# Layer 3 of a four-layer kernel: the convolution of a second chunk moved to VectorE and ScalarE, the maximum cut into 2, 3 and 3 chunks

**Trace summary.** One profiled execution on the slowest core, in us unless ns is written; L12 is line 12 of the kernel. 1 busy time (PEld: TensorE's weight loads), 2 busy tenths in 40 slices (PEclk: granted clock), 3 DMA queues, 4 the chain that ended last, 5 costly groups with the idle time before them and its releaser, 6 DMA issues. The chain is left out here.

```text
span 1408.6 us, 19450 instructions
## 1 busy us (share of the span) xinstructions
PE 1208.6 (86%) x6034; PEld 932.7 (66%) x6034; DVE 996.7 (71%) x1982; ACT 628.7 (45%) x1136; POOL 331.0 (24%) x282
## 2 busy tenths in 40 slices
PE   0889999999999999867268899999965999999985
PEld 0666767676767676645136778888864777777763
DVE  5768696969696878352686875555545689999885
ACT  2124444343535253333164445555542565655552
POOL 3120313232231313030242343333311111111000
PEclk9989999999999999979559999999986999999997
DMA  4321222121212101000202201111024212222100
GB/s 132 120 61 60 60 76 60 61 74 45 90 45 75 60 31 61 30 16 13 73 30 90 90 31 61 60 60 60 1 57 108 67 50 67 75 74 82 34 16 30
DMA packets 55591, 84.07 MB, mean 60 GB/s; under 512 B 13004, under 2 KB 45788, under 8 KB 51188
## 3 DMA queue, kind: packets, MB, share of 16 engines
q1 hardware_dynamic: 48608, 75.12, 17.1%
q10 hardware_dynamic: 6932, 8.30, 1.7%
HBM read 74.75 MB, written 8.65 MB: 59 GB/s over the span
## 5 line engine op out<-in xcount | busy, mean ns | idle before, releaser
L1444 DVE TENSOR_TENSOR hid_lo<-hid,hid_hi 128x512 fp32r<-128x512 f32 x128 | 93.5, 734 | 97.1 <-ACT hid_hi L1346 96.9
L1345 ACT ACTIVATE hid<-bank 128x512 f32<-128x512 f32 x128 | 76.5, 597 | 137.0 <-PE bank L1268 137.0
L1285 PE MATMUL bank<-w2hi,hid_hi 128*128 128x256 f32 x512 | 130.4, 287 | 4.3 <-ACT hid_hi L1346 4.3
L1939 PE MATMUL bank<-hc_part,taps 128*128 128x512 f32 x504 | 134.0, 411 | 0.0
L1285 PE MATMUL bank<-w2lo,hid_hi 128*128 128x256 f32 x512 | 128.8, 284 | 0.0
L413 ACT ACTIVATE hid<-bank 128x512 f32<-128x512 f32 x64 | 38.1, 596 | 191.6 <-PE bank L747 186.2
L747 PE MATMUL bank<-hg_part,wproj 128*128 128x512 f32 x384 | 114.5, 434 | 8.3 <-DVE hg_part L586 5.1
L1939 PEld LDWEIGHTS bank<-hc_part,taps 128*128 128x128 f32 x504 | 94.6, 193 | 23.6 <-issue 3.2
L1285 PEld LDWEIGHTS bank<-w2hi,hid_hi 128*128 128x128 f32 x512 | 98.3, 192 | 15.4 <-ACT hid_hi L1346 7.6
L747 PE MATMUL bank<-du_part,wfc 128*128 128x512 f32 x384 | 105.4, 416 | 1.2 <-DVE mean_r L603 1.2
L747 PE MATMUL bank<-xa_part,w 128*128 128x512 f32 x384 | 100.9, 402 | 4.5 <-DVE xa_part L723 4.2
(11 more groups left out here) (255 smaller groups left out, 2693.2 us busy)
## 6 DMA issues: line engine op xcount, KB each, us to landing
w1raw<-in_L_ffn_w SPq DMA_DIRECT2D x8, 1024.0 KB, 5.3
w2raw<-in_L_ffn_w SPq DMA_DIRECT2D x8, 1024.0 KB, 4.8
w1e<-in_L_ffn_w SPq DMA_DIRECT2D x8, 1024.0 KB, 4.9
w2e<-in_L_ffn_w SPq DMA_DIRECT2D x8, 1024.0 KB, 4.9
places_b<-places SPq DMA_DIRECT2D x32, 256.0 KB, 4.5
xc<-in_xp SPq DMA_DIRECT2D x32, 129.0 KB, 2.2
xu<-in_xp SPq DMA_DIRECT2D x32, 128.0 KB, 2.3
xd<-in_xp SPq DMA_DIRECT2D x32, 128.0 KB, 2.3
```

The costliest lines, as they stand in the source:

```text
L1285: nc.tensor.matmul(sums_of(place, i), hid_hi[:, g % 2, i * P:(i + 1) * P], wpart[:, c, :], start=c == 0 and i % 2 == 0 and wpart is w2hi, ...
L1345: nc.scalar.activation(hid[:, g % 2, :], bank[g % 2][:], ACT.Gelu_apprx_tanh)
L1444: nc.vector.tensor_tensor(hid_lo[:, g % 2, :], hid[:, g % 2, :], hid_hi[:, g % 2, :].bitcast(F32), ALU.subtract).then_inc(lo_ready, 1)
L1939: return nc.tensor.matmul(out, lhsT, rhs, start=start, stop=stop)
```

**Starting point.**

| what | value |
|---|---|
| median of 3 runs | 1413.48 us (1410.28 to 1415.58) |
| profiled execution, own time | 1410.36 us |
| profiled execution, span | 1408.6 us |
| PE busy over the span | 1208.6 us (86%) |
| DVE busy over the span | 996.7 us (71%) |
| ACT busy over the span | 628.7 us (45%) |

**Computes.**

```python
def act_quant(x):
    scale = 127.0 / jnp.clip(jnp.max(jnp.abs(x), axis=-1, keepdims=True), 1e-05)
    return jnp.clip(jnp.round(x * scale), -128, 127) / scale
...
h = bit_linear(x, w1)                                   # 256 -> 1024
h = depthwise_conv1d(h.transpose(0, 2, 1), conv_w, conv_b)
h = h.transpose(0, 2, 1)
h = jax.nn.silu(h)
return bit_linear(h, w2)                                # 1024 -> 256
```

**Change tried.** Chunk 6 joins chunk 7: its convolution no longer runs on TensorE but as `middle_tap` and `outer_taps` (`CV` falls from 7 to 6). The maximum's pieces become chunks 0-1, 2-4 and 5-7 in place of 0-1, 2-5 and 6-7. On VectorE the lower part of the quantized input comes ahead of the result of the pair that ends. On TensorE the second product runs in two halves of four chunks, one ahead of the turning of the input and one behind it.

```diff
--- before.py
+++ after.py
@@ -1553,7 +1553,7 @@
 
         block = ctx.enter_context(nc.Block())
         CONSTS = 1
-        CV = HC - 1
+        CV = HC - 2
         DV = HC - CV
         YCOLS = (E // 2) * D
         PIECES = 4
@@ -1718,7 +1718,7 @@
                     nc.scalar.copy(x3_of(f).rearrange("p o n -> p (o n)"), all_of(x3)).then_inc(kept, 1)
                 if b is not None:
                     gate(b, 4)
-                    upper_hidden(b, 6)
+                    middle_tap(b, 6)
                     gate(b, 5)
                     middle_tap(b, 7)
                 if f is not None:
@@ -1727,7 +1727,7 @@
                         act.wait_ge(xt_done, KD * f + k + 1)
                         nc.scalar.copy(xh_part[:, 0, k, :], bank[6 + k][:]).then_inc(xhi_ready, 1)
                 if b is not None:
-                    gate(b, 6)
+                    gate_outer(b, 6)
                     gate_outer(b, 7)
                 if o is not None:
 
@@ -1840,7 +1840,7 @@
                     nc.vector.tensor_tensor(xh_part[:, 1, k, :], bank[6 + k][:], xh_part[:, 0, k, :].bitcast(F32), ALU.subtract).then_inc(xlo_ready, 1)
 
             HALF = HC // 2
-            PARTS = (slice(0, 2), slice(2, 6), slice(6, HC))
+            PARTS = (slice(0, 2), slice(2, 5), slice(5, HC))
             JOINS = 4
 
             def largest(b, part):
@@ -1922,12 +1922,12 @@
                 back(lower_hidden, 5)
                 front(center_and_scale)
                 front(normalize_and_shift)
-                back(lower_hidden, 6)
                 front(input_scale)
                 front(eight_bit_input)
+                back(outer_taps, 6)
                 back(outer_taps, 7)
+                front(lower_input)
                 tail(result)
-                front(lower_input)
                 back(largest, 1)
                 back(join, 1)
 
@@ -2018,15 +2018,17 @@
                 pe.wait_ge(diag2_ready, b + 1)
                 mm(bank[5][:], ones[:], all_of(diag2), True, True).then_inc(rb2_done, 1)
 
-            def second_product(b):
-                pe.wait_ge(sr_ready, HC * b + HC)
-                for c in range(HC):
+            def second_product(b, half):
+                if half == 0:
+                    pe.wait_ge(sr_ready, HC * b + HC)
+                for c in range(half * HC // 2, (half + 1) * HC // 2):
                     pe.wait_ge(q2_ready, HC * b + c + 1)
                     for i in range(TILES):
 
                         m = mm(bank[4 + i // HT][:, i % HT * D:(i % HT + 1) * D], q2[:, c, i * P:(i + 1) * P], wq2[:, c * D:(c + 1) * D],
                                c == 0 and i % HT == 0, c == HC - 1 and i % HT == HT - 1)
-                m.then_inc(o_done, 1)
+                if half == 1:
+                    m.then_inc(o_done, 1)
 
             def body(o, b, f):
                 def tail(part, *args):
@@ -2050,8 +2052,9 @@
                 tail(turn_largest)
                 for c in range(HC):
                     if c == 6:
-                        tail(second_product)
+                        tail(second_product, 0)
                         front(turn_input)
+                        tail(second_product, 1)
                     if c < CV:
                         back(convolve, c)
                     if c + 2 < HC:
```

**Forecast.** The prediction took one chain per pair in layer 3, TensorE then VectorE alone, as the bound. With the maximum level, about +0.6 us for each of eight pairs gave +4 to +5 us, 1418 us; it forecast 1417, range 1403 to 1427.

**Effect.** The changed kernel takes 1409.51 us (median of 22 runs, 1399.15 to 1412.81), the kernel before, run beside it, 1412.77 us (22 runs). The forecast was 1417 us, 0.25% slower than the 1413.48 us on which it was built, so the sign is wrong, although the time lies in the range.

A forecast was written before the change was run, and what follows sets the result against it.

The forecast's parts named there:

- the sign: Whole kernel: the change was forecast to make it slower, 1417 us; slower by over 0.5% was given 0.34.
- the price of a three-chunk piece: Layer 3's maximum on VectorE: three chunks about 2.54 us, two such pieces 5.07, the same as 3.814 + 1.256 before.
- the strongest way to the other side: Layer 3's maximum: three chunks at the two-chunk rate, 1.88 us each, saving 1.3 us per pair, leaving 1407 us.
- faster by over 0.5%: Whole kernel: the outcome that the change speeds it up by more than 0.5%, given a chance of 0.29.
- within 0.5%: Whole kernel: the outcome that its time changes by no more than 0.5% either way, given a chance of 0.37.
- VectorE's added work: Layer 3's chain on VectorE: chunk 6's lower part leaves (0.69 us), two outer-tap passes come (about 1.45): +0.6 to +0.75 per pair.
- Nothing for TensorE's 2.34 us: Chunk 6's convolution on TensorE: removing its 2.34 us gains nothing, as TensorE still idles 0.67 us for the maximum.
- The orders: Input's lower part ahead of the result on VectorE, second product halved on TensorE: moves work without shortening the chain.

**Why the forecast was wrong.**

The main cause of the measured gain: the two last pieces of the maximum, which lie one behind the other on VectorE at the end of the chain that sets a pass of layer 3's loop (one pair of sequences), fell from 3.87 + 1.26 us (four and two chunks) to 1.91 + 1.93 (three and three). With the joins behind them the stretch that holds them is 1.28 us shorter per pass. Doing this alone to the kernel before took a pass from 37.87 to 36.77 us and the kernel to 0.9921 of its time (0.9891 to 0.9951). The rest of the change did the opposite: with the old pieces it took a pass to 38.67 us and the kernel to 1.0058 (1.0035 to 1.0081). The two together leave 0.43 us per pass and 0.9973. Eight times 0.43 is 3.4 us, and the medians differ by 3.3; that the two agree so closely is in part luck, as the layers ahead differ by up to 6 us between the profiled executions of these kernels.

- **The step that failed: the price of a three-chunk piece.** The forecast took it halfway between two chunks (1.256 us) and four (3.814), at 2.54 us, so that the maximum would stay level at 5.07 us and only the added taps would count. It measured 1.916 us, the sum 3.83. The cost has a step in it: one chunk 0.679 us, two 1.25, three 1.92, four 3.81, five 4.68. Up to three it grows by about 0.62 us a chunk; four and five go at 0.95 and 0.94 a chunk. Between two points on either side of a step, the middle is no estimate. The forecast named the right case (1.88 us a piece, 1407 us) as the strongest way to the other side, and gave "faster by over 0.5%" 0.29 and "within 0.5%", which is what came, 0.37.
- **VectorE's added work was sized a little low.** The lower part of chunk 6 left and its two tap instructions came: +0.6 to +0.75 us were expected (-0.69 and about +1.45). Between the starts of the instructions around them, a pass lost 0.49 us and gained 1.33, so +0.84: the taps cost less than expected, but the lower part gave back less still. The instruction that left had held the chain for 0.60 us from its start to the next one's, and the way from the normalisation to the input's maximum grew by 0.11 without it. With -1.28 for the maximum and +0.84 for the taps the sum is -0.44 us a pass, and measured is -0.43.
- **"Nothing for TensorE's 2.34 us" holds for what was taken away, not for what the new order needs.** In the changed kernel with the old pieces TensorE idles 2.12 us ahead of the turning of the maximum (its transposes of the joined maximum), so the time freed became idle time. But what chunk 6's place is worth hangs on the orders. With the pieces of 2, 3 and 3 and the old orders (on VectorE the result ahead of the input's lower part, on TensorE the second product whole), a pass takes 36.77 us with chunk 6 on TensorE and 37.70 with it moved: the move costs 0.93. With the new orders it takes 38.05 and 37.44: the move gains 0.61, because the second half of the second product now stands where only chunk 6 stood, and both there hold back the first products.
- **The orders.** That they would move work without shortening the chain missed a small part: with the old orders put back a pass takes 37.70 us, 0.26 more, since the input's lower part ends later and TensorE then comes last at the turning. The whole kernel then took 1416.51 us, 7.0 more than the changed kernel, where eight passes explain 2.1; in its profiled execution the layers ahead, whose code is the same, took 3.6 us more than in the changed kernel. The rest stays open.
- **Why the pieces alone gain more than the whole change.** With chunk 6 on TensorE and the old orders, VectorE's chain has none of the 0.84 us. The gain then ends at TensorE, which reaches the turning without idle time; 1.10 of the 1.28 us come through.

The Trainium skill, "Advanced Engine Details and Errata", section "SBUF Cachelines", says that accesses which each go to a different 16-byte line pay a penalty, and that a line needs two hits to absorb the latency. In this kernel each access of a piece goes to another chunk, 2 KB away, and pieces of two and three chunks pay almost nothing: 1024 columns of a two-chunk piece take 1.256 us, 1024 columns in one run (the input's maximum, L1822) 1.211. From four chunks on, 1.83 to 1.86 ns a column against 1.23 to 1.25, a penalty is there. The Trainium skill and the measurement differ for two and three places, and the measurement decides: here the step lies between three and four places read in turn. What makes three places cheap was not tested, nor what four neighbouring columns for each output would cost.

**What to carry to other kernels.**

For a reduction over an outer dimension, do not take the price of one number of places from that of another; measure the very number that the change uses: here a cut from 2, 4, 2 to 2, 3, 3 was worth 1.28 us on the chain while the columns read stayed the same. When a change has several parts, do the cheapest alone first: here one line gave 0.79%, and the rest, which moved a convolution off an engine that waits for another, gave most of it back (a pass of 37.44 us in place of 36.77). Before work is moved from one engine to another, ask whether the engine that takes it has room on the chain that sets the time: here VectorE had none.

**What the runs showed of the hardware.**

VectorE's maximum over chunks (fp32, 512 outputs per partition) costs 0.68, 1.25, 1.92, 3.81 and 4.68 us for one to five chunks; chunks 516 words apart in place of 512 leave four at 3.76 us. Its sum over 2048 columns in runs of 512, to a single output, takes 2.29 us. Layers 0 to 2, with the same code, took 1045.3 to 1051.3 us in the profiled executions of these kernels, a spread larger than the 3.3 us that the change brought; the length of a pass, which in the middle passes of one kernel repeats within 0.1 us at full granted clock, was the steadier measure here.
